# Merging equal edges by three VectorE steps on four edge blocks at once in a graph network kernel

**Profiler page.** How to read it: one execution, slowest core, us unless ns; L and a number is a source line. 1 busy time by engine, 2 the same in 40 slices (tenths; PEclk the granted TensorE clock), 3 DMA queues, 4 the chain that set the end, 5 groups by cost and what they waited for, 6 DMA issues and landing times.

```text
span 3994.9 us, 37349 instructions
## 1 busy us (share of the span) xinstructions
PE 2484.9 (62%) x10524; PEld 1309.2 (33%) x10524; DVE 1921.9 (48%) x4048; ACT 1072.5 (27%) x2573; POOL 1587.5 (40%) x1664
## 2 busy tenths in 40 slices
PE   0211211111112667879777737999999999997198
PEld 0000100000000222434322215666666666665044
DVE  3544655444543224231300035777777777776610
ACT  0433234333332000100010013444444444443101
POOL 0566356666667000030000035565655656554100
PEclk6555655555555999889899968999999999999597
DMA  9960292000003997023179926888888888886152
GB/s 383 377 229 2 74 374 99 2 2 2 3 2 127 340 405 300 0 66 107 58 258 326 315 76 201 244 251 242 250 246 243 250 246 249 246 246 186 42 161 65
DMA packets 466771, 728.60 MB, mean 182 GB/s; under 512 B 70351, under 2 KB 340736, under 8 KB 466668
## 3 DMA queue, kind: packets, MB, share of 16 engines
q1 hardware_dynamic: 389492, 611.92, 44.3%
q0 software_dynamic: 65680, 109.05, 10.8%
q10 hardware_dynamic: 11496, 6.49, 0.6%
HBM read 444.96 MB, written 282.31 MB: 182 GB/s over the span
## 4 chain that ended last, share of the span: by engine, by line
PE 47%; DVE 21%; issue 15%; DMA 12%; another core or an unknown queue 2%; ACT 1%; POOL 1%; ACTq 1%; SPq 0%; DVEq 0%; POOLq 0%
DMA G<-adj_d 11%; DVE G L1263 8%; PE PS L581 7%; DVE G L1264 6%; PE PS L751 5%; PE PS L775 4%; PE PS L780 4%; PE PS L807 4%; PE PS L809 4%; PE PS L808 4%; PE PS L774 2%; PE PS L759 2%; PE PS L842 1%; PE PS L724 1%
## 5 line engine op out<-in xcount | busy, mean ns | idle before, releaser
L514 POOL DMA_INDIRECT adj_d<-D,place x782 | 750.2, 959 | 542.3 <-issue 223.8
L508 POOL DMA_INDIRECT G<-tab_sv,src_e x784 | 745.4, 951 | 509.7 <-issue 440.9
L1263 DVE SCALAR_TENSOR_TENSOR G<-PS,G 128x256 bf16<-128x256 f32 x782 | 355.5, 480 | 315.4 <-issue 146.4
L624 PE MATMUL PS<-OSF,onesb 3*128 3x512 bf16 x200 | 101.2, 610 | 530.1 <-DVE G L1264 260.4
L1468 DVE TENSOR_TENSOR_SCAN RB<-mring,RB,PS 128x512 f32<-128x512 bf16 x196 | 251.4, 1282 | 133.0 <-issue 113.3
L1046 ACT ACTIVATE G<-PS 128x512 f32<-128x512 f32 x196 | 117.1, 597 | 655.8 <-DVE G L1264 470.7
L775 PE MATMUL PS<-VT 128*128 128x128 f32 x1568 | 274.0, 277 | 0.0
L984 ACT ACTIVATE OSF<-PS 128x512 f32<-128x512 f32 x392 | 212.7, 595 | 222.4 <-PE PS L581 217.2
L550 POOL DMA_INDIRECT run_d<-V,head_i x25 | 24.0, 959 | 593.7 <-ACT V L1136 586.4
L1448 DVE TENSOR_TENSOR_SCAN HTx<-PS,HTx,D 128x512 f32<-128x512 f32 x196 | 250.3, 1277 | 1.7 <-remote 1.0
L1453 DVE TENSOR_TENSOR_SCAN ST<-PS,ST,M 128x512 f32<-128x512 f32 x196 | 250.1, 1276 | 0.0
(11 more groups left out here) (326 smaller groups left out, 4373.0 us busy)
## 6 DMA issues: line engine op xcount, KB each, us to landing
G<-adj_d SPq DMA_DIRECT2D x350, 512.0 KB
frac_d<-OSF SPq DMA_DIRECT2D x196, 512.0 KB
adj_d<-RB SPq DMA_DIRECT2D x7, 12800.0 KB, 59.2
run_d<-RB SPq DMA_DIRECT2D x4, 12992.0 KB
VT<-run_d SPq DMA_DIRECT2D x196, 256.0 KB
mring<-cut_d SPq DMA_DIRECT2D x196, 128.0 KB
HTx<-seg_d SPq DMA_DIRECT2D x196, 128.0 KB
OSF<-cnt_d SPq DMA_DIRECT2D x42, 512.0 KB
```

Source lines behind the costliest of these rows:

```text
L508: pool.indirect_dma_start(dest, None, table, bass.IndirectOffsetOnAxis(ap=idx, axis=0)).then_inc(done, 16)
L514: pool.indirect_dma_start(adj_d, bass.IndirectOffsetOnAxis(ap=place[:, 2 * w + k:2 * w + k + 1], axis=0), pay[:, w, k, :], None).then_inc( ...
L1263: v.scalar_tensor_tensor(junk[:, w % 2, k, :], PS[:, bank, c], off_f[:, 2 * w + k:2 * w + k + 1], wrow[:, s, c], ALU.is_equal, ALU.mult, a ...
```

**Starting point.**

| what | before |
|---|---|
| median of 3 runs | 4004.68 us |
| profiled execution | 3996.64 us, its span 3994.9 us |
| mean granted TensorE clock | 0.795 |
| busy PE / DVE / ACT / POOL | 2484.9 / 1921.9 / 1072.5 / 1587.5 us |
| first and last scatter of a merged block start at | 116.4 and 1297.3 us |
| first and last L1263 start at | 113.6 and 1250.9 us |

**Task.**

```python
def _L0_gnn_ref(h, edges, W_msg, b_msg, W_ih, W_hh, b_ih, b_hh):   # two rounds of GRU message passing
    for t in range(W_msg.shape[0]):
        m_in = jnp.concatenate([h[src], h[dst]], axis=-1)
        m = m_in @ W_msg[t].T + b_msg[t]
        agg = jax.ops.segment_sum(m, dst, num_segments=n_nodes)
        ...
# L1: weighted graph convolution
deg = jax.ops.segment_sum(w, col, num_segments=N)
norm = deg_inv_sqrt[row] * w * deg_inv_sqrt[col]
out = jax.ops.segment_sum(norm[:, None] * (x @ W)[row], col, num_segments=N) + b
# L2: attention with a softmax over the edges of each target node
# L3: mean over the neighbours
neigh_sum = jax.ops.segment_sum(h[edge_src], edge_dst, num_segments=n_dst)
...
h = jnp.maximum(_layernorm(x, axis=-1), 0.0)
x = x + _L0_gnn_ref(h, edge_index_t, ...)
h = jnp.maximum(_layernorm(x, axis=-1), 0.0)
x = x + _L1_gnn_ref(h, edge_index, edge_weight, ...)
h = jnp.maximum(_layernorm(x, axis=-1), 0.0)
x = x + _L2_gnn_ref(h, ..., src, dst)
h = jnp.maximum(_layernorm(x, axis=-1), 0.0)
x = x + _L3_gnn_ref(h, src, dst, ...)
```

**Patch.** Merging is no longer split in two parts and no longer uses ScalarE for sums. It takes four blocks of 256 edges at once (98 steps): VectorE compares with `tensor_tensor` (`is_equal`), multiplies with the weights with `tensor_tensor`, and sums with `tensor_reduce`, each as one instruction for the first tiles and one for the second, on f32 buffers in SBUF of which there are three. First tiles (k=0) are compared with the 128 edges of their own tile only; second tiles (k=1) with all 256 of the block. TensorE fills four banks per step, two sets of banks in turn, and refills a set once the product has read it. The weight transposes and the first fused weights come before the merging, and so does the splitting of the attention biases (`bq`); the masks, prefix sums and the layernorm come behind all of it. The rows of keys and weights are stored to DRAM with 784 numbers per partition in one piece, where before they went in pieces of 128; the zero fill of `run_d` moves ahead of the stores of masks and prefix sums. A scatter waits for one counter in place of two. The diff is cut to its core.

```diff
         halves = AH[:, :, :].bitcast(bf16)
         split1, split2 = halves[:, :, 0:F], halves[:, :, F:2 * F]
         off_f = big[:, 0:TR]
-        noff = big[:, TR:2 * TR]
-        junk = big[:, 2 * TR:2 * TR + 3 * WIN].bitcast(bf16).rearrange("p (s k c) -> p s k c", s=2, k=3)
-        wrow = big[:, 2560:2560 + 2 * PC].rearrange("p (s c) -> p s c", s=2)
-        apart = big[:, 3584:3584 + 2 * WIN].rearrange("p (s c) -> p s c", s=2)
+        sums = [big[:, TR:TR + 6 * PC], vf[:, 0:6 * PC], HT[:, 0:6 * PC]]
         pieces = HT[:, 0:3 * TR].bitcast(bf16).rearrange("p (m k c) -> p m k c", m=3, k=2)
         rest = HT[:, 3 * TR:4 * TR]
+        w_row = mring[:, :, :].rearrange("p a b -> p (a b)").bitcast(f32)[:, 0:TR]
         adj = big[:, 0:4 * 2 * CW].rearrange("p (s c u) -> p s c u", s=4, u=2)
         resid = big[:, 0:NBR * F].rearrange("p (b f) -> p b f", f=F)
         onehot = m2.bitcast(bf16).rearrange("p (s k c) -> p s k c", s=2, c=CW)
...
                 sp.dma_start(tile[0:FULL - nfull * P, nfull, :], a[name][nfull * P * TILE:FULL * TILE].rearrange("(p e) -> p e", e=TILE)).then_inc(eld, 16)
                 sp.dma_start(tile[FULL - nfull * P:FULL - nfull * P + 1, nfull, 0:REST], a[name][FULL * TILE:E].rearrange("(o e) -> o e", o=1)).then_inc(eld, 16)
 
+            whole = E // TR
+            sp.dma_start(w_row[0:whole, :], a["edge_weight"][0:whole * TR].rearrange("(p e) -> p e", e=TR)).then_inc(wrl, 16)
+            sp.dma_start(w_row[whole:whole + 1, 0:E - whole * TR], a["edge_weight"][whole * TR:E].rearrange("(o e) -> o e", o=1)).then_inc(wrl, 16)
+
             def fill(j):
                 sp.dma_start(adj_d[j * SZ:(j + 1) * SZ, :].rearrange("(p k c) u -> p k (c u)", p=P, c=CW),
                              rb[:, 0:2 * CW].unsqueeze(1).to_broadcast([P, NBR, 2 * CW])).then_inc(fsem[j], 16)
...
                         pool.wait_ge(filled, pool.value_load(gate_i[0:1, g:g + 1], min_val=1, max_val=NCH))
                         pool.sem_inc(opened, 1)
                         for w in range(g * GW, (g + 1) * GW):
-                            if w % 2 == 0 or w == g * GW:
-                                pool.wait_ge(summed, min(w // 2 * 2 + 2, NW))
-                                pool.wait_ge(counted, w // 2 + 1)
+                            if w % 4 == 0 or w == g * GW:
+                                pool.wait_ge(summed, w // 4 + 1)
                             issue(0, g, w)
                     if g >= 1:
                         landed(0, g - 1)
...
 
             pe.wait_ge(prep2, 2)
             for b in range(EB):
-                last = nc.tensor.transpose(PS[:, 4 + b // 4, (b % 4) * P:(b % 4 + 1) * P], off_f[:, b * P:(b + 1) * P], ident[:, :])
+                last = nc.tensor.transpose(PS[:, 2 + b // 4, (b % 4) * P:(b % 4 + 1) * P], off_f[:, b:b + (P - 1) * EB + 1:EB], ident[:, :])
             last.then_inc(rowt, 1)
 
-            def merge(start, stop):
-
-                for j in range(start, stop):
-                    g, s = j // 2, j % 2
-                    if s == 0:
-                        pe.wait_ge(rld[g % 4], 16 * (g // 4 + 1))
-                    if j >= 4:
-                        pe.wait_ge(summed, 2 * j - 6)
-                    for k, bank in enumerate((KBANK[j % 4], WBANK[j % 4])):
-                        last = nc.tensor.matmul(PS[:, bank, :], onesb[0:3, :], ring[g % 4][0:3, (2 * k + s) * PC:(2 * k + s + 1) * PC], start=True, stop=True)
+            def merge():
+
+                for j in range(NP):
+                    b0 = 4 * (j % 2)
+                    pe.wait_ge(rld[j % 4], 16 * (j // 4 + 1))
+                    if j >= 2:
+                        pe.wait_ge(prod, j - 1)
+                    for k in range(2):
+                        for s in range(2):
+                            last = nc.tensor.matmul(PS[:, b0 + 2 * k + s, :], onesb[0:3, :], ring[j % 4][0:3, (2 * k + s) * PC:(2 * k + s + 1) * PC], start=True, stop=True)
                     last.then_inc(keyed, 1)
 
-            merge(0, PA)
-            pe.wait_ge(summed, 2 * PA)
             pe.wait_ge(ldw, 16 * 20)
             for g in range(8):
                 n = state["tr"]
...
                     last = nc.tensor.matmul(PS[0:1, 4, 0:384], bmcol[:, t, m:m + 1], ih[:, :, m, :], start=m == 0, stop=m == 1)
                 last.then_inc(pwt, 1)
             pe.wait_ge(cg, 2)
+            pe.wait_ge(rowsd, 1)
+            merge()
+            pe.wait_ge(prod, NP)
 
             pe.wait_ge(tailsd, 1)
             for u, t in enumerate((P_t, lead)):
...
             def row_load(g):
                 act.dma_start(ring[g % 4][0:3, :].rearrange("m (k c) -> m k c", k=2), row_d[:, :, g * 2 * PC:(g + 1) * 2 * PC]).then_inc(rld[g % 4], 16)
 
-            def merge(start, stop):
-
-                for j in range(start, stop):
-                    s, ws = j % 2, range(2 * j, min(2 * j + 2, NW))
-                    act.wait_ge(keyed, j + 1)
-                    if j >= 2:
-                        act.wait_ge(summed, 2 * j - 2)
-                    nc.scalar.activation(wrow[:, s, :], PS[:, WBANK[j % 4], :], ACT.Copy).then_inc(wcopy, 1)
-                    if j >= 1:
-                        act.wait_ge(counted, j)
-                    for w in ws:
-                        nc.scalar.activation(apart[:, w % 2, :], PS[:, KBANK[j % 4], w % 2 * WIN:(w % 2 + 1) * WIN], ACT.Abs, bias=noff[:, 2 * w:2 * w + 1]).then_inc(far, 1)
-                    for w in ws:
-                        act.wait_ge(far, w + 1)
-                        last = nc.scalar.activation(apart[:, w % 2, :], apart[:, w % 2, :], ACT.Relu, bias=1.0, scale=-1.0, accum_out=pay[:, w, 0, 1:2])
-                    last.then_inc(counted, 1)
-                    if s == 1 and j // 2 + 4 < -(-NP // 2):
-                        row_load(j // 2 + 4)
+            def merge():
+
+                for g in range(NP - 4):
+                    act.wait_ge(keyed, g + 1)
+                    row_load(g + 4)
 
             act.wait_ge(rowsd, 1)
             for m in range(3):
                 for k in range(2):
-                    act.dma_start(row_d[m, k, :].rearrange("(b p e) -> p b e", p=P, e=TILE), pieces[:, m, k, :].rearrange("p (b e) -> p b e", e=TILE)).then_inc(rowst, 16)
-            act.wait_ge(rowst, 96)
-            for g in range(4):
-                row_load(g)
-            merge(0, PA)
+                    act.dma_start(row_d[m, k, :].rearrange("(p c) -> p c", p=P), pieces[:, m, k, :]).then_inc(rowst, 16)
             take([wt[:, g * 512:min((g + 1) * 512, NWB * P)] for g in range(8)])
             act.wait_ge(ldb, 96)
             for t in range(2):
...
                 for half in range(2):
                     nc.scalar.activation(US[:, t, half, :], PS[:, 6 + half, 0:384], ACT.Copy)
                 nc.scalar.activation(bgate[0:1, t, 0:384], PS[0:1, 4, 0:384], ACT.Copy).then_inc(cg, 1)
+            act.wait_ge(rowst, 96)
+            for g in range(4):
+                row_load(g)
+            merge()
             ln_sqrt(1)
-            merge(PA, NP)
             take(groups(HT))
 
             def first_pass():
...
                 step(v.reciprocal(rstd[:, 0:NBR], rstd[:, 0:NBR]))
                 v.scalar_tensor_tensor(h, c, 0.0, bc(rstd), ALU.max, ALU.mult).then_inc(h_ready, 1)
 
-            def merge(start, stop):
-
-                for j in range(start, stop):
-                    s, bank = j % 2, KBANK[j % 4]
+            def merge():
+
+
+                def shaped(j):
+                    n = min(4 * j + 4, NW) - 4 * j
+                    T = sums[j % 3].rearrange("p (u x) -> p u x", u=2)
+                    return n, T[:, :, 0:n * TILE].rearrange("p u (w e) -> p u w e", e=TILE), T[:, :, n * TILE:3 * n * TILE].rearrange("p u (w e) -> p u w e", e=WIN)
+
+                def rows(j, k, n):
+                    return PS[:, 4 * (j % 2) + 2 * k:4 * (j % 2) + 2 * k + 2, :].rearrange("p b c -> p (b c)")[:, 0:n * WIN].rearrange("p (w e) -> p w e", e=WIN)
+
+                def equal(j):
+                    n, T0, T1 = shaped(j)
+                    keys = off_f[:, 8 * j:8 * j + 2 * n].rearrange("p (w k) -> p w k", k=2).unsqueeze(3)
                     dve.wait_ge(keyed, j + 1)
-                    dve.wait_ge(wcopy, j + 1)
-                    dve.wait_ge(far, min(2 * j + 2, NW))
-                    for w in range(2 * j, min(2 * j + 2, NW)):
-                        c = slice(w % 2 * WIN, (w % 2 + 1) * WIN)
-                        if w >= 2:
-                            dve.wait_ge(summed, w - 1)
-                        for k in range(2):
-                            v.scalar_tensor_tensor(junk[:, w % 2, k, :], PS[:, bank, c], off_f[:, 2 * w + k:2 * w + k + 1], wrow[:, s, c], ALU.is_equal, ALU.mult, accum_out=pay[:, w, k, 0:1])
-                        v.tensor_scalar(junk[:, w % 2, 2, :], PS[:, bank, c], off_f[:, 2 * w + 1:2 * w + 2], 0.0, ALU.is_equal, ALU.add, accum_out=pay[:, w, 1, 1:2]).then_inc(summed, 1)
-
-            merge(0, PA)
```

(68 more changed lines are left out.)

**Forecast.** VectorE's merging was taken as the bound: 98 steps in about 1020 us, from near 100 to 1120, then 66 us of stage, first pass near 1190 instead of 1253; with a 24.5 us wait, 70 to 85 us won: 3930 us, range 3830 to 4015.

**Effect.** Run time went down by 0.83%.

The kernel after takes 3974.56 us, the median of 8 runs (3963.62 to 3981.48), the kernel before 4008.0 us in 8 runs (3999.41 to 4012.89). The ratio is 0.9917, with a 95% interval of 0.9905 to 0.993: 33 us won, where the forecast of 3930 us meant 75. The profiled executions have spans of 3965.4 and 3994.9 us.

A forecast was written before the change was run, and what follows sets the result against it.

The forecast's parts named there:

- VectorE's merging sets the time: Merging: the first pass starts only when all 391 blocks are merged, about 2.9 us per block in steady merging before.
- 9.4 us a step and 1020 us in all, ending near 1120: New merging: 98 steps, 9.4 us each undisturbed plus 1 us for GpSimd, starting near 100 us.
- the undisturbed price: Merging step without GpSimd's disturbance: 7.4 us of VectorE work with fixed costs plus 2.0 us exposed refill, 9.4 us.
- the exposed refill of the PSUM banks: Merging step: four matmuls behind the product, needed by the next comparison, at half of a pair's 1.0 us, 2.0 us exposed.
- The flat microsecond: Merging step: 1 us added for GpSimd to each step of 9.4 us.
- the little idle time of VectorE's scans beside the gathers: Basis for adding only 1 us for GpSimd: scans of 1.28 us beside gathers idled only 1.7 us in 196.
- masks and layernorm, "66 us": Stage moved behind merging: takes 66 us there, so the first pass begins near 1190 us, where before it began at 1253.
- a tax on short instructions: Old merging: VectorE, busy 300 of 630 us, stalls behind short instructions (480 ns) that come while GpSimd issues.
- GpSimd no longer sets the start of the first pass: Scatters beside merging: 782 need 987 us, close behind VectorE, and set only the first pass's last column part.
- Nothing behind it changes: Kernel behind the start of the first pass: nothing changes, so some 70 to 85 us are won.
- The other side: Merging: six instructions each stall about a microsecond, steps over 11.5 us, end no earlier than 1230, 66 us exposed: 4040 us; slower 0.13.

The follow-up runs named there:

- the other loop: Kernel after with two VectorE loop lines swapped, the product of step j ahead of the reductions of step j-1: 3981.81 us, ratio 0.985 to the kernel before.

**Why the prediction was wrong: the scatters set the pace, and work behind them waits for them.**

**The main cause of the measured 33 us.** GpSimd's stream of 782 scatters ends last in this part of the kernel, before and after. Before, it began at 116.4 us and ended at 1298 us, with a hole of 67 us in the middle, where the masks and the layernorm stood and no merged sums came. The change closed the hole, began the stream at 94.1 us and ended it at 1183 us, 115 us earlier. But it put masks, prefix sums, layernorm and split behind the merging, where they took 128 us in place of the 66 that were forecast, because waits for semaphores were drawn out while the scatters streamed and just behind them. So the unzipping of the adjacency, which had begun 42 us ahead of the end of the last scatter, now began 62 us behind it, at 1245.2 us in place of 1256.6. From the stream's 115 us, 11 were left at the first unzipped tile, 40 at the last, since a wait of 24.6 us between them was gone, and 29.5 at the end of the profiled executions.

**What the change did to the stream.** The kernel before was not held by the scatters alone: GpSimd waited 151.1 us for merged sums, the hole included, and 56.6 us, in 14 waits, for an unnamed releaser. These waits fell to 37.6 us and to none. But 67 us came back, since a scatter kept GpSimd busy for 1045 ns on average in place of 959. So the forecast's premise that VectorE's merging sets the time held in part for the kernel before, and hardly for the kernel after.

**That the scatters were the cause was shown by taking them away.** With half of them left out, four to a step and with pauses, a merging step took 8.91 us and merging with the stage behind it was done at 997.5 us in place of 1245.2; the kernel took 3715.6 us beside 4002.2 of the kernel before. With none of them these marks were the same within 0.6 us. So neither VectorE's work nor TensorE's set them, nor a fixed price of each scatter, but how dense the stream is and how long it lasts. The slowness also came with delay. In the kernel after, GpSimd's pauses ended at 160 us and the steps became slow at 250 us. With the stage in the middle, where the stream had stopped for 79 us, steps were undisturbed again until 728 us, though the pauses had ended at 600 us. With the shorter steps of the other loop it took from 144 to 200 us. This fits a line that fills up while the stream lasts, and has to drain.

**The merging, forecast at 9.4 us a step and 1020 us in all, ending near 1120.** It ended at 1117.3 us, and the undisturbed price was right to 6%: 8.9 us, of which 2.04 us are the exposed refill of the PSUM banks (forecast 2.0). But only the first 20 steps ran so. From about 250 us on a step took 11.2 us. The flat microsecond that the forecast added for GpSimd came to 2.3, and the end was met by luck: merging began at 75 us, not at 100, and took 1042 us, not 1020. I had taken the little idle time of VectorE's scans beside the gathers of the attention as proof that long instructions do not suffer beside GpSimd. They do not: the durations are the same to 0.01 us (0.69, 1.21, 2.28). What suffers is the wait for a semaphore, and the scans beside the gathers waited 1.7 us in all. In addition GpSimd was busy there only five to six tenths of the time.

**The step that failed: masks and layernorm, "66 us", "now come behind it, and the first pass begins near 1190".** The forecast moved a duration that had been measured while GpSimd was dry to a place where it is not. The stage has 51 us of VectorE work there, and 54 us with the biases in the kernel before. It took 56 us with no scatters about, 69 us in the middle of the kernel before, 128 us behind the merging of the kernel after, 101 us in the middle of the new merging, where 25 scatters fell in it, and 112 us when the old merging was done first. The term was mis-sized by 62 us. As merging ended where it had been forecast, the first tile came 55 us later than forecast. That is more than the 42 us between the forecast and the measured gain; the parts behind it are not split further. The rows had a sign of it: in steady merging VectorE was busy 300 of 630 us and idle between short instructions. The forecast read that as a tax on short instructions, when it was, at least in part, one on every wait while GpSimd streams.

**"GpSimd no longer sets the start of the first pass" was wrong as well.** With the stage put back into the middle of the new merging, the first tile was unzipped at 1172 us, 73 us earlier than in the kernel after. But after 16 tiles VectorE stood for 68 us, until 25 us behind the end of the last scatter, and the kernel took the same time (0.9893 of the kernel before, against 0.9917). In the two places that were tried, the stage either starved the stream or was drawn out beside it.

**"Nothing behind it changes" did not hold either.** 10.6 us were lost behind the last tile, in a stretch where TensorE's granted clock was 0.78 in place of 0.86. Why it was lower is open.

**What else the change needed.** The 52 MB zero fill for `run_d` was moved ahead of the stores, which I had passed over. With the fill alone put back behind them the kernel took 4052 us beside 4002 us of the kernel before, in one run each, and its first tile was unzipped 102 us later than in the kernel after. So without that move the change would have lost some 50 us. The new order under the old merging, with the fill left where it was, cost 2.8%.

**The other side.** The forecast's way to a slower kernel was a microsecond of stall in each of six instructions, steps over 11.5 us, and the stage exposed. The steps came to 11.2 us, close to that, but the stall is not one of each instruction: it is 2.3 of the 4.3 us that a comparison waits for TensorE. Merging ended at 1117 us and not at 1230, since it had begun 25 us earlier and its first 20 steps were undisturbed.

**What is open.** Why a step beside the full stream takes 11.2 us with two different loops, whose undisturbed steps are 8.9 and 7.0 us, is not shown. From about 400 us on eight scatters pass in it, but between 250 and 400 us nearly nine did, so a fixed ratio does not explain it. That semaphore increments stand in such a line shows in their times, which the trace keeps and the views leave out. A scatter adds 16 to its semaphore when it has landed. With half the scatters nearly all of these increments are recorded (6199 of 6256), and the last one stands 0.4 us behind the last packet. In the kernel after only 1784 of 12512 are recorded, and the last one stands 13 us behind the last packet, at 1197.2 us; from 1126 to 1145 us increments of VectorE and of scatters come in turns, each kind 1.4 us apart. The increment by which TensorE releases VectorE stands at 1181.1 us, 51 us behind the modelled end of its products. What serves this line so slowly, and where the missing records went, is open. The writing of the trace can hardly be the cause: the profiled execution of the kernel after took 3967.6 us, the others 3963 to 3981 us.

**What to carry to other kernels.**

Find the stream that ends last before sizing the engines around it, here 782 indirect DMAs (scatters issued by GpSimd) at 1.26 to 1.40 us, and count what starves it and what must wait behind it. A stage priced from a trace is priced with its neighbours: before moving it, look at what GpSimd does in the new place, above all when the stage is a chain of small steps that wait for each other. When an order changes, go through the DMA queue of the moved stores too: a large fill that was hidden can end up in front of the next read.

**What the runs showed of the hardware.**

- After GpSimd had issued scatters without a pause for some time (90 us in the kernel after), waits for TensorE and VectorE were released late, though VectorE's instructions kept their durations: a refill of four matmuls held VectorE 4.3 us in place of 2.04; small steps of VectorE that wait for the one before came 1.38 us apart; 28 small matmuls that end by the profile at 1129.6 us released VectorE at 1181. 14 scans of VectorE that wait for nothing followed each other every 0.32 us beside the same scatters. With the scatters halved and paused the refill was back at 2.04 us and the stage took 56 us. The lateness outlived the stream: the last scatter's issue ended at 1183 us, and 14 tiny products issued from 1185.3 to 1188.4 us released VectorE at 1209.8.
- TensorE was held up too. With the stage in the middle of merging its products on unzipped tiles first started every 0.2 to 0.4 us, and from 1233.5 to 1258 us every 2.1 to 4.2 us, though each took 0.6 us and their operands were ready. The last scatter there had started at 1238.0 us.
- The 16 increments of a scatter's semaphore were recorded up to 0.4 us behind the last packet with half the scatters, and up to 13 us behind it in the kernel after.
- The Trainium skill, Perfetto Trace Analysis, in the section Per-instruction lifecycle, says that the profile's end of a matmul is computed from its size, and that the semaphore is seen by the others only later. The traces agree: the modelled end stood 2.3 us (steady merging) to 51 us ahead of the release, so a late release shows only in the start of who waits.
- The Trainium skill, GPSIMD Engine Reference, in the section Specifications, says that GpSimd shares its way into SBUF with VectorE, and that the two contend when VectorE reads two SBUF inputs or runs in a two-port mode. The comparisons and products read one input from SBUF and one from PSUM, and their durations did not change beside scatters. GpSimd's own did: 1.10 us in place of 0.96 on many scatters, up to 1.79. No run here tells whether that is this contention.
- The granted clock of TensorE stayed at its lower level, 0.50 (1.2 GHz), in every stretch of steady merging in both kernels; between the two parts of the merging of before it was 0.66. Later, over the same 453 matmuls, it was 0.86 in one profile and 0.78 in the other, and these took 170 and 183 us.
